# Gathers of a graph network in groups of 6, 6, 6, 5, 5, known waits first, and a bfloat16 table for the look-ups

## What was changed

In the convolution stream a lap's gathers go in groups of 6, 6, 6, 5 and 5, so a pass of the loop has 10 borders where it had 14. At a border the wait for the ring place comes first, then that for the last gather of the group before the last, at a lap's start that for the index copy, and the wait for the landed heads last. The register load of a lap no longer stands behind the wait for the index copy. `pairs_in` is raised behind the first gather of the next group, by the pairs that are then known to be complete.

```diff
-RELEASES = 7
+STREAM_GROUPS = (6, 6, 6, 5, 5)
...
+                            for turn, end in enumerate(borders):
+                                first = borders[turn - 1] if turn else 0
+                                lap, at = 2 * i + first // (2 * RING), first % (2 * RING)
+                                follows = again or turn > 0
+                                if at == 0:
+                                    pool.tensor_copy(idx[:, first:first + 2 * RING], idx_all[:, bass.ds(lap * (2 * RING), 2 * RING)])\
+                                        .then_inc(idx_ready.sem, 1)
+                                    reuses = again or first > 0
+                                    if reuses:
+                                        _, lasts = nc.values_load_multi_w_load_instructions(
...
+                                if reuses:
+                                    wait_for_step(pool, released, taken, lasts[(at + end - first - 1) // 2] + 1)
+                                    pool.sem_inc(issuing.sem, 1)
+                                if again or turn > 1:
+                                    pool.wait_ge(last_landed[turn % 2].sem, last_landed[turn % 2].at(i * (8 * TAILS_C) + 16 * (turn // 2)))
+                                    pool.sem_inc(issuing.sem, 1)
+                                if at == 0:
+                                    pool.wait_ge(idx_ready.sem, idx_ready.at(lap + 1))
+                                    pool.sem_inc(issuing.sem, 1)
+                                if follows:
+                                    pool.wait_ge(landed.sem, landed.at(i * (16 * HEADS_C) + 16 * (first - turn)))
+                                    pool.sem_inc(issuing.sem, 1)
+                                for s in range(first, end):
+                                    pool.indirect_dma_start(
...
+                                    if s == first and follows:
+                                        ahead = pairs_by[turn - 2] if turn > 1 else pairs_by[turn - 2] - OF_ROUND // 2 if again else 0
+                                        known = pairs_by[turn - 1] if turn else pairs_by[-1] - OF_ROUND // 2
+                                        pool.sem_inc(pairs_in.sem, known - ahead)
```

```diff
-                                pool.wait_ge(idx_ready.sem, idx_ready.at(i * (RP // RC) + c + 1))
-                                pool.sem_inc(issuing.sem, 1)
                                 for t in range(places.start, places.stop):
                                     turn, place = divmod(t, GROUP)
+                                    if place == 0 and (again or turn >= 2):
+                                        pool.wait_ge(last_landed[turn % 2].sem, last_landed[turn % 2].at(i * (8 * TAILS_R) + 16 * (turn // 2)))
+                                        pool.sem_inc(issuing.sem, 1)
+                                    if t == places.start:
+                                        pool.wait_ge(idx_ready.sem, idx_ready.at(i * (RP // RC) + c + 1))
+                                        pool.sem_inc(issuing.sem, 1)
                                     if place == 0 and (again or t >= GROUP):
                                         pool.wait_ge(landed.sem, landed.at(i * (16 * HEADS_R) + turn * (16 * (GROUP - 1))))
-                                        if again or turn >= 2:
-                                            pool.sem_inc(issuing.sem, 1)
-                                            pool.wait_ge(last_landed[turn % 2].sem, last_landed[turn % 2].at(i * (8 * TAILS_R) + 16 * (turn // 2)))
                                         pool.sem_inc(issuing.sem, 1)
```

```diff
-                at_lo = sb(done, "at_lo", [P, 2 * U * P])
+                at_lo = sb(done, "at_lo", [P, 2 * U * P], BF16)
...
                                     for half in range(2):
-                                        last_mm = pe.matmul(ps_f[:, b * 1024 + half * 512:b * 1024 + half * 512 + COLS // 2],
-                                                            at_lo4[:, k, u, :], s_table[:, half * (COLS // 2):(half + 1) * (COLS // 2)],
-                                                            start=True, stop=True)
+                                        for part in range(3):
+                                            at = part * COLS + half * (COLS // 2)
+                                            last_mm = pe.matmul(ps_f[:, b * 1024 + half * 512:b * 1024 + half * 512 + COLS // 2],
+                                                                at_lo4[:, k, u, :], s_split[:, at:at + COLS // 2],
+                                                                start=(part == 0), stop=(part == 2))
```

```diff
-                    link(dve.tensor_copy(s_table[:, bass.ds(g * (G * R16), G * R16)], s_out[:, :]))
+                    split3(dve, link, s_out, s_rest, s_parts)
...
+                    act_e.copy(s4[:, :, bass.ds(g * G, G), :], s_parts[:, :].rearrange("p (k g c) -> p k g c", k=3, g=G))
```

77 lines of the change are left out of this document (26 added, 51 removed).

## The program it belongs to

```python
# 1: two transformer convolutions, 4 heads
kj = k[src] + e;  vj = v[src] + e
alpha = einsum('ehc,ehc->eh', q[dst], kj) / sqrt(C)
w = softmax over the edges of one dst of alpha
out = segment_sum(vj * w, dst) + x @ Ws + bs
...
# 2: sum of the edges' attributes by dst, MLP, layer norm
# 3: relation attention, 16 relations
score = S_src[src, etype] + S_dst[dst, etype] + s_rel[etype]
alpha = softmax of score over the edges with the same (dst, etype)
aggr = segment_sum(alpha * x[dst]);  attention over the 16 relations
...
# 4: two RGCN layers, 4 relations
m = (x[src] @ W[edge_type]) * edge_weight
out = segment_sum(m, dst) + x @ root + bias
```

## The kernel as it stood

| | us |
|---|---|
| median of 3 runs | 7359.98 |
| lowest and highest run | 7355.11, 7368.92 |
| the profiled execution, its own time | 7371.93 |
| its span in the trace | 7370.2 |
| granted TensorE clock, share of 2.4 GHz | 0.683 |

### Its profile

One profiled execution on the slowest core, in us unless ns is written; L12 is line 12 of the kernel. 1 busy time (PEld: TensorE's weight loads), 2 busy tenths in 40 slices (PEclk: granted clock), 3 DMA queues, 4 the chain that ended last, 5 costly groups with the idle time before them and its releaser, 6 DMA issues. The chain is left out here.

```text
span 7370.2 us, 103466 instructions
## 1 busy us (share of the span) xinstructions
PE 3474.0 (47%) x21149; PEld 2739.6 (37%) x21150; DVE 3804.0 (52%) x8853; ACT 1977.3 (27%) x5226; POOL 3629.7 (49%) x3965
## 2 busy tenths in 40 slices
PE   3466665663555555535788822243232234232332
PEld 1355655551444444424444412232232233222232
DVE  5555555556555555557677779822232222232333
ACT  1345444441555455533344410110000001000001
POOL 1455555541555555511566502246666654666664
PEclk8777777786666666667899965576566557666655
DMA  3444444443333333311211100021111112111111
GB/s 118 125 142 143 143 140 135 141 123 111 104 101 103 102 103 102 103 64 34 61 55 55 50 5 0 7 96 43 44 43 44 44 50 90 42 44 44 44 44 49
DMA packets 371162, 569.61 MB, mean 77 GB/s; under 512 B 86858, under 2 KB 247772, under 8 KB 370524
## 3 DMA queue, kind: packets, MB, share of 16 engines
q0 software_dynamic: 140272, 311.94, 14.7%
q1 hardware_dynamic: 230764, 256.45, 10.6%
HBM read 509.24 MB, written 58.86 MB: 77 GB/s over the span
## 5 line engine op out<-in xcount | busy, mean ns | idle before, releaser
L682 POOL DMA_INDIRECT ring<-kv_table,idx x1568 | 1496.7, 955 | 1235.5 <-issue 817.8
L1992 POOL DMA_INDIRECT rows_in<-rel_table,idx x1568 | 1486.7, 948 | 845.4 <-issue 477.7
L1192 PE MATMUL ps_s<-rows_in,onehot 128*128 x3520 | 722.5, 391 | 1674.9 <-SPq L2008 1445.3
L1192 PEld LDWEIGHTS ps_s<-rows_in,onehot 128*128 128x128 f32 x3520 | 675.9, 295 | 1721.5 <-issue 1720.1
L1219 DVE TENSOR_TENSOR acc<-acc,ps_s 128x128 f32 x880 | 251.3, 286 | 1507.8 <-PE ps_s L1192 1488.9
L811 PE MATMUL ps_s<-pv,lent 128*128 128x136 f32 x3520 | 821.0, 387 | 109.6 <-DVE acc L870 109.3
L811 PEld LDWEIGHTS ps_s<-pv,lent 128*128 128x128 f32 x3520 | 705.5, 280 | 148.0 <-DVE acc L870 136.1
L887 DVE TENSOR_TENSOR key<-ps_q,key 128x528 f32<-128x528 f32 x440 | 305.7, 707 | 802.8 <-ACT pv L767 561.8
L1201 DVE TENSOR_SCALAR onehot<-iota_row,dloc_e,ewn_e 128x128 f32<-128x128 f32 x1772 | 544.2, 357 | 191.2 <-issue 151.3
L1720 PE MATMUL ps_f<-s_table,at_lo 128*128 128x392 f32 x1408 | 565.7, 549 | 97.2 <-DVE found L1777 89.5
L766 ACT COPY key<-ring 128x256 f32 x880 | 352.9, 401 | 938.9 <-POOLq L676 566.4
(11 more groups left out here) (316 smaller groups left out, 4692.2 us busy)
## 6 DMA issues: line engine op xcount, KB each, us to landing
dl_row<-dloc_slots SPq DMA_DIRECT2D x132, 640.0 KB, 3.8
eb<-in_edge_attr SPq DMA_DIRECT2D x440, 128.0 KB
ring<-kv_table,idx POOLq DMA_INDIRECT x1568
rows_in<-rel_table,idx POOLq DMA_INDIRECT x1568
flags<-flag_rows SPq DMA_DIRECT2D x88, 168.0 KB
rel_table<-y_out SPq DMA_DIRECT2D x14, 1024.0 KB, 4.3
lo_row<-lo_rows SPq DMA_DIRECT2D x44, 256.0 KB, 4.1
rel_table<-y_out SPq DMA_DIRECT2D x14, 768.0 KB, 3.5
```

The costliest lines, as they stand in the source:

```text
L682: pool.indirect_dma_start(ring3[:, s % (2 * RING), :], None, kv_table, bass.IndirectOffsetOnAxis(ap=idx[:, s:s + 1], axis=0))\
L1192: last_mm = pe.matmul(to, one(n, j), ring_rows(places[m], j), start=(j == 0), stop=(j == 1))
L1992: pool.indirect_dma_start(rows3[:, t, :], None, table, bass.IndirectOffsetOnAxis(ap=idx[:, t:t + 1], axis=0))\
```

## Forecast, written ahead of the run

Gathers were taken to bound the streams and RGCN sums, look-ups the scores' end. Streams -345, scores -62, projection +3, RGCN -55 sum to -459: 7371.9 to 6913 us, as a median 6900, range 6830 to 7030.

## Measured

The edit saved 5.1% of the run time.

The changed kernel takes 6986.18 us (median of 4 runs, 6977.43 to 6990.23), the kernel before 7363.03 in the same comparison: a ratio of 0.9487, interval 0.9471 to 0.9504. The forecast was 6900 in a range from 6830 to 7030. The gain is 377 us where 459 were summed up. The profiled execution has a span of 6975.6 us.

What follows compares the result with a forecast made beforehand.

Steps and rivals of the forecast that it cites:

- What bounds the streams: Convolution streams: both run at the pace of the gathers, GpSimd idle before them for 638 and 598 us.
- Fewer borders: Convolution streams: 140 groups instead of 196 in a stream, with a border no longer for a longer group.
- Order of waits: Stream borders: only one event left between landing and issue, saving 0.2 to 0.3 us, taken as 0.27.
- The register load: Stream lap starts: the load of 1.28 to 3.18 us runs while GpSimd still issues, so a lap's first gather costs a border.
- Rival 1: Streams: the register load is not hidden at 54 lap starts, +119 us, giving 7019; chance 0.10.
- rival 2: Streams: landings grow later under denser traffic, the late share doubling on 139 borders, +119 us, giving 7019; chance 0.13.
- The floor: Streams: work behind the gathers needs 1126 and 1052 us, under the forecast 1209 and 1178; 6 us given back each.
- The interlock: Streams: full ring at chunk borders makes ScalarE and GpSimd wait for each other, +757 us, giving 7657; chance 0.03.
- The scores: Relation scores: bfloat16 look-ups at 0.18 us a matmul, loop 2.72 us for 3.09; 75 us, taken as -62.
- rival 3: Scores' look-ups: TensorE at the low clock throughout, +30 us instead of -62, giving 6992; chance 0.10.
- RGCN: RGCN sums: fewer steps behind the last wait at borders and index copies, 27 us a layer, -55 us for two.
- The projection: Projection: added VectorE operations and ScalarE copies covered by idle time but for the last group, +3 us, bounds +1 and +9.

Runs made afterwards that it cites:

- warm: Changed kernel with 40 extra bfloat16 matmuls a chunk on TensorE before its wait for the alphas, in both streams; ratio 0.9450, first stream 1250.3 us.
- groups7: Changed kernel with a lap's 28 stream gathers in four groups of 7; ratio 0.9441, streams 1264.9 and 1178.6 us.
- groups10: Changed kernel with a lap's stream gathers in groups of 10, 9 and 9; ratio 0.9386, streams 1257.0 and 1148.7 us.
- half_edges10: groups10 without the edge matmuls of every second tile in the first stream, all edge rows still fetched; ratio 0.9354, first stream 1232.1 us.
- f32_table: Changed kernel with the scores' look-ups in a float32 table again and the RGCN sums' old order of waits; ratio 0.9636, scores 766.6 us.
- wider: Changed kernel with stream groups of 10, 9, 9, 40 extra matmuls a chunk in the first stream alone, and RGCN groups of 8; ratio 0.9114, 6746 us.

## Looking back

### Why the prediction was right, and where its sum was off

The measured 6986 us lies in the stated range, but 11 us beyond the band of the forecast itself (6830 to 6975): it is the wide range, drawn to take in the first three rivals, that holds it, and 16 us that the scores won beyond their term helped. Two of the signs named for being wrong came in the first stream: waits at `taken`, and ScalarE's wait for GpSimd nearly gone while the stream takes 1261 us and not 1209.

**What bounds the streams** was right: waits at borders could be taken away, and 281 us went in the two streams. **Fewer borders**: by the forecast's own numbers 1.35 us each in the second stream (1.65 less 0.30); measured 1.42; in the first 1.59 and 1.15, as part of it only became a stand at the ring. **Order of waits**: 0.27 forecast, 0.20 to 0.32 measured. **The register load** runs ahead, as read from the loop's end in the earlier trace rows; undone it costs 25 and 66 us. Rival 1 is gone.

**The failed size** is the idle time of a border after the change, 1.89 and 1.65 us, in which the late share of before was kept (0.55 and 0.31) and 0.27 taken off. Counted border by border, the 112 borders inside the laps idle 1.69 us in the second stream where 1.83 stood before: 0.14 less and not 0.27, about the 15 us over the forecast's 423. In the first, warm, where GpSimd hardly stands at the ring, has 2.07 us, as the kernel before: nothing less, and 490 us for 456. So landings did come later; this is rival 2 at somewhat under half its price. Where the sequencer really waited for the heads, they landed on average 3.25 us after the last of them was started before and 3.53 in warm; in the second stream 3.01 before and 3.15 now. Besides, the 0.30 us inside a group was read off one row and is 0.33 on average, so a border before cost 2.07 and 1.83 us and not 2.16 and 1.92; that is 6 us of the miss in each stream.

When landings are late shows in the traces. SyncE fetches 640 KB (`dl_row`) once a chunk, in the first stream with ten loads of 128 KB of edge rows close behind; here in the changed kernel:

```profile
1026.12 0.36 SPq L703 DMA_DIRECT2D dl_row<-dloc_slots  x1
1028.11 5.64 SPq L723 DMA_DIRECT2D eb<-in_edge_attr  x10
```

Of the waits in which the heads landed more than 3 us after the last one's start, 68 of 70 in the first stream before and 67 of 69 in warm end within 14 us of the issue of `dl_row`, in the second stream 32 of 33 before and 35 of 40 now within 6 us; the rest of the waits average 2.8 us. So late landings go with the chunks, 44 in a stream, and there are about as many of them with 139 borders as with 195, while the forecast gave each border its share. That these loads hold the gathers up is read from the timing; no run moves them.

**The floor** was the step with the wrong reasoning. "Stage minus ScalarE's wait" gave 1126 us, 25.6 us a chunk, and 6 us to give back. While ScalarE waited the other engines still worked, so that time was no slack of the whole chain: groups7 and groups10 put the floor at 1257 to 1265 us, 28.9 us a chunk. That is just above the gathers' own 1250, so the chain cost the first stream some 13 us, and another 10 behind it: with a full ring 50 us pass from the start of the last gather to the end of the last sum into `acc` (1484.5 to 1534.4) where 40 did. Part of the 28.9 us is TensorE at half clock behind its wait for the alphas, as warm and half_edges10 show together.

**The interlock** (rival 4) was rightly held unlikely, but my count wouldn't have priced groups of 10: I expected hundreds of us and saw none.

**The scores** won 78 us, not 62: 0.18 us a matmul was right, a loop of 2.79 and, the next, 2.69 against 2.72, the onehot 479 ns. The full sum was 75, and the discount for the clock was wrong; TensorE's pause between look-ups grew from 0.20 to some 0.6 us, but the stage's clock fell only from 0.92 to 0.90, so rival 3 didn't come. **RGCN**: 50 us for 55; f32_table, with the old order, takes 26 and 25 more than the kernels beside it. **The projection**: 322.2 us from the second stream's last sum into `acc` to the first gather of the scores for 317.0, +5 within its bounds of +1 to +9; in f32_table, without the split, they are 316.9.

Against 459 the span shows 394.6 (7370.2 to 6975.6). The terms missed are 57 in the first stream with its end, 18 in the second, 5 in the RGCN sums, 2 in the projection, and 16 won in the scores: 66, the rest being rounding. The medians give 377, since the profiled execution of before lay 9 us over its median and that after 9 under its own.

### What to carry to other kernels

At a border between groups of transfers, put the waits whose answer is known early ahead of the one that ends last, and make the groups as long as the ring allows; here groups of 10 in a ring of 28 tiles won the second stream another 58 us and did the first, already at its floor, no harm, and the RGCN sums, still in groups of 4, won 81 us each by groups of 8. A floor read as "stage minus one engine's wait" is too low wherever other engines work on during that wait: take it from a kernel in which the suspected bound is truly out of the way. Ask when landings are late before giving each border a share of the lateness: here it came once a chunk, with another queue's loads. When a stage stops gaining from what used to bind it, look at the granted clock of the engine behind it.

### What was not expected of the hardware

Extra matmuls shortened a stage. Forty of them a chunk raised the granted clock of the first stream from 0.77 to 0.85 and took 14 us off it, in wider 41 (1257.0 to 1215.7, from one chip to another); ten float32 matmuls less a chunk lowered it to 0.70, and the stage gained 25 us, again from one chip to another, where 47 or more were expected.

A register load of 14 values on GpSimd takes 1.27 to 3.19 us (median 1.40) and runs beside gathers already in the queue.
